# Two-layer local-attention stage: scores by halves, last feed-forward tiles side by side, statistics added on DVE, norms spread in two-byte parts

### What does this kernel compute?

```python
def _layer(x, wqkv, qs, ksc, wo, lg, lb, w1, b1, w2, b2):
    h = shift_token(x)
    q, k, v = split(h @ wqkv, 3)              # 8 heads of 64
    q, k = l2norm(q) * qs, l2norm(k) * ksc
    q, k = rotary_xpos(q, k)
    o = local_attention(q, k, v)
    x = x + o @ wo
    h = shift_token(x)
    mu, var = h.mean(-1), h.var(-1)
    h = (h - mu) / sqrt(var + 1e-05) * lg + lb
    a, g = split(h @ w1 + b1, 2)              # 682 each
    return x + (a * gelu(g)) @ w2 + b2

def local_attention(q, k, v):                 # windows of 128 queries, 256 keys
    ...
    mask = (i < j) | (i > j + WINDOW) | (j == -1)
    sim = where(mask, -max, sim)
    return softmax(sim) @ bv
```

### What does the change do?

- Scores: the 128 queries of a window are multiplied in two halves of 64, each with only the 192 keys that it can see, so each product uses 64 rows by 64 columns of PE in place of 64 by 128.
- Feed-forward: the sixth tiles of `a` and `g` (42 rows each) are put into one product of 128 columns, `a` at columns 0 to 41 and `g` at 64 to 105, from zero-padded weights of their own. In the second product the high and low part of the sixth hidden tile lie in one tile of 106 rows. DVE makes the low part of it, POOL no longer does.
- Layer norm: DVE adds the two tiles of 128 features before the mean, and the two tiles of squares before the variance; PE has one product for each statistic in place of two. The variance stands behind three projections in place of two; ACT's logarithm and exponential of the variance stand one copy later.
- Norms: ACT takes the exponential twice, once into two-byte floats and once into four-byte floats; DVE makes from both one two-byte tile that holds high parts in some rows and low parts in others; the spreading product is of two-byte floats.

```diff
@@ pe: spread_norms, scores
-                now(pe, rk_ready, n, 2 * half + 2)
+                now(pe, rk_split, n, half + 1)
...
-                    last = mm(ps[:, rk_banks(2 * half + t // 2).start + t % 2, :], spread[rows, :], rk[rows, half, :],
+                    last = mm(ps[:, rk_banks(2 * half + t // 2).start + t % 2, :], spread[rows, :], rk_parts[rows, :],
...
-                        last = mm(ps[:, score_bank(d, e), i * 2 * WINDOW:(i + 1) * 2 * WINDOW], q_hat[rows, p, w * P:(w + 1) * P],
-                                  kT[rows, p, w * P:w * P + 2 * WINDOW], start=True, stop=True)
+                        for half in range(2):
+                            queries = slice(half * HALF, (half + 1) * HALF)
+                            keys = slice(half * HALF, half * HALF + SEEN)
+                            last = mm(ps[queries, score_bank(d, e), i * 2 * WINDOW + keys.start:i * 2 * WINDOW + keys.stop],
+                                      q_hat[rows, p, w * P + queries.start:w * P + queries.stop],
+                                      kT[rows, p, w * P + keys.start:w * P + keys.stop], start=True, stop=True)
@@ pe: mean, variance
-                mm(ps[:, 0, :], mean_of[:, :], mid[:, 0, 1:CHUNK + 1], start=True, stop=False)
-                mm(ps[:, 0, :], mean_of[:, :], mid[:, 1, 0:CHUNK], start=False, stop=True).then_inc(mean_done.sem, 1)
+                mm(ps[:, 0, :], mean_of[:, :], mid_sum[:, :], start=True, stop=True).then_inc(mean_done.sem, 1)
...
-                now(pe, squares_ready, n)
-                mm(ps[:, 1, :], mean_of[:, :], squares[:, 0, :], start=True, stop=False)
-                mm(ps[:, 1, :], mean_of[:, :], squares[:, 1, :], start=False, stop=True).then_inc(var_done.sem, 1)
+                now(pe, squares_summed, n)
+                mm(ps[:, 1, :], mean_of[:, :], squares[:, 0, :], start=True, stop=True).then_inc(var_done.sem, 1)
@@ pe: feed_forward
+                now(pe, hidden_ready, n, FFT - 2)
+                up_product(LAST_BANK, lambda r, kt: w1_last[:, r, kt, :]).then_inc(both_done.sem, 1)
...
+                    now(pe, hh_hi, n)
+                    now(pe, last_lo, n)
+                    for r in (HI, LO):
+                        last = mm(ps[:, 6 + ot, :], w2_last[0:LAST_ROWS, r, ot * P:(ot + 1) * P], hh_last[0:LAST_ROWS, :],
+                                  start=False, stop=(r == LO))
@@ pe: turn
                 mean(n)
                 if more:
-                    project(n + 1, 0)
-                    project(n + 1, 1)
+                    for j in range(3):
+                        project(n + 1, j)
                 variance(n)
@@ dve
+            def split_norms(n, half):
+                now(dve, rk_ready, n, 3 * half + 3)
+                v.scalar_tensor_tensor(rk_parts[:, :], rk_parts[:, :], low_rows[:, 0:1], rk[:, half, :], ALU.mult, ALU.add)\
+                    .then_inc(rk_split.sem, 1)
...
                 with_sines(n + 1, 1)
+                split_norms(n + 1, 0)
                 rotate(n + 1, 0)
                 rotate(n + 1, 1)
                 scale_unit(n + 1, 0)
                 scale_unit(n + 1, 1)
                 with_cosines(n + 1, 2)
+                split_norms(n + 1, 1)
                 hidden_tile(n, 0)
...
-                hidden_tile(n, 5)
+                last_hidden_tile(n)
                 scale_unit(n + 1, 3)
+                last_low_part(n)
...
+                v.tensor_tensor(mid_sum[:, :], mid[:, 0, 1:CHUNK + 1], mid[:, 1, 0:CHUNK], ALU.add).then_inc(mid_ready.sem, 1)
...
+                now(dve, squares_ready, n)
+                v.tensor_tensor(squares[:, 0, :], squares[:, 0, :], squares[:, 1, :], ALU.add).then_inc(squares_summed.sem, 1)
@@ act: norms, order of the copies
+                    f(rk_parts[:, :], rk[:, half, :], ACT.Exp, scale=-0.5, bias=consts[:, 2:3]).then_inc(rk_ready.sem, 1)
+                    now(act, rk_ready, n, 3 * half + 2)
                     f(rk[:, half, :], rk[:, half, :], ACT.Exp, scale=-0.5, bias=consts[:, 2:3]).then_inc(rk_ready.sem, 1)
...
-                    if last_turn is not None and j == 1:
+                    if last_turn is not None and j == 2:
                         norm_scale(last_turn)
```

More of the change, by code:

```diff
@@ L22 @@
 AX = mybir.AxisListType.X
+AXES = mybir.AxisListType.XY
 P = 128
@@ L40 @@
 QK_SCALE = 8.0
+HALF = WINDOW // 2
+SEEN = WINDOW + HALF
 FF = 682
 FFT = -(-FF // P)
-FF_LAST = FF - (FFT - 1) * P
+FF_FULL = (FFT - 1) * P
+FF_LAST = FF - FF_FULL
 GATE_WEIGHTS = KT * HID + HID + HIDT * DIM
@@ L109, in dss_and_windows_and_decay @@
         m = {}
-        for engine in ("sp", "dve", "act", "pool"):
-            m[engine + "_turn"] = sem(engine + "_turn")
+        for engines in (("sp", "pe", "act"), ("dve", "pool")):
+            shared = sem("_".join(engines) + "_turn")
+            for engine in engines:
+                m[engine + "_turn"] = shared
         m["ps"] = ctx.enter_context(nc.psum_tensor("banks", [P, 8, 512], F32))
@@ L1105, in stage_windows @@
     EARLY = 4
+    LAST_BANK = 5
+    LAST_ROWS = HEAD + FF_LAST
     with ExitStack() as ctx:
@@ L1144, in stage_windows @@
         rs = sb("rs", [P, CHUNK])
+        mid_sum = rs
         wide = sb("wide", [P, 2 * DEEP, CHUNK])
@@ L1162, in stage_windows @@
         hidden = sb("hidden", [P, 2, CHUNK])
+        hh_last = sb("hh_last", [P, CHUNK], BF16)
+        w2_last = sb("w2_last", [P, 2, DIM], BF16)
+        last_cols = sb("last_cols", [P, FFT + 1])
+        w1_last = sb("w1_last", [P, 2, KT, P], BF16)
         with_cos = sb("with_cos", [P, TILE_SLOTS, CHUNK])
         rk = sb("rk", [P, 2, CHUNK])
-        spread = sb("spread", [P, P])
+        spread = sb("spread", [P, P], BF16)
         spread_cols = sb("spread_cols", [P, 2])
+        low_rows = sb("low_rows", [P, 1])
+        rk_parts = sb("rk_parts", [P, CHUNK], BF16)
         neg_q_col = sb("neg_q_col", [P, 1])
@@ L1281, in load_parts, with load_last @@
                 load(parts[:, :, first:end], m["next_layer"][:, :, first:end], signal_sem)
+            def load_last(layer, weights):
+                for kt in range(KT):
+                    for half in range(2):
+                        at = to_w1 + (2 * kt + half) * FF + FF_FULL
+                        load(w1_last[:, :, kt, half * HEAD:half * HEAD + FF_LAST], weights[:, :, at:at + FF_LAST], ffn_in.sem)
+                to = slice(to_w2 + (FFT - 1) * DIM, to_w2 + FFT * DIM)
+                for rows in (slice(0, FF_LAST), slice(HEAD, LAST_ROWS)):
+                    load(w2_last[rows, :, :], weights[0:FF_LAST, :, to], ffn_in.sem)
+                load(last_cols[HEAD:LAST_ROWS, :], a["layer_cols"][layer, 0:FF_LAST, 11:18],
+                     ffn_in.sem)
             def load_rope(turn, chunk):
@@ L1316, in _ @@
             exchange_halves(0)
+            sp.wait_ge(made, EDGES)
+            load_last(0, parts)
             with sp.Fori(1, CHUNKS) as n:
@@ L1467, in mean, with up_product @@
                 now(pe, s_masked, n)
-                mm(ps[:, 0, :], mean_of[:, :], mid[:, 0, 1:CHUNK + 1], start=True, stop=False)
-                mm(ps[:, 0, :], mean_of[:, :], mid[:, 1, 0:CHUNK], start=False, stop=True).then_inc(mean_done.sem, 1)
+                mm(ps[:, 0, :], mean_of[:, :], mid_sum[:, :], start=True, stop=True).then_inc(mean_done.sem, 1)
             def variance(n):
-                now(pe, squares_ready, n)
-                mm(ps[:, 1, :], mean_of[:, :], squares[:, 0, :], start=True, stop=False)
-                mm(ps[:, 1, :], mean_of[:, :], squares[:, 1, :], start=False, stop=True).then_inc(var_done.sem, 1)
+                now(pe, squares_summed, n)
+                mm(ps[:, 1, :], mean_of[:, :], squares[:, 0, :], start=True, stop=True).then_inc(var_done.sem, 1)
             def feed_forward(n, layer, next_made):
+                def up_product(bank, weights):
+                    for kt in range(KT):
+                        last = product_of_parts(nc, ps[:, bank, :], lambda r: weights(r, kt), lambda r: normed[:, r, kt, :],
+                                                start=(kt == 0), stop=(kt == KT - 1))
+                    return last
                 now(pe, normed_ready, n)
                 pe.wait_ge(ffn_in.sem, layer)
-                for j in range(FFT):
-                    rows = P if j < FFT - 1 else FF_LAST
+                for j in range(FFT - 1):
                     if j >= 2:
@@ L1487, in feed_forward @@
                         else:
-                            now(pe, rk_ready, next_made, 3)
+                            now(pe, rk_ready, next_made, 4)
                     for bank, first, done in ((2 + j % 2, FF, g_done), (4 + j % 2, 0, a_done)):
@@ L1496, in feed_forward @@
                             now(pe, hidden_ready, n, j - 1)
[L1497 to L1501, removed]
+                        at = first + j * P
+                        up_product(bank, lambda r, kt: w1[:, r, kt, at:at + P]).then_inc(done.sem, 1)
```

(96 more changed lines are left out.)

26 lines of the change are left out of this document (16 added, 10 removed).

### Where does the old version spend its time?

The page is one execution under the profiler, slowest core; times in us unless marked ns, Lnnn a source line. Parts: engine busy times, 40 slices in busy tenths (PEclk is TensorE's granted clock), DMA queues, the critical chain, the costliest instruction groups (busy, mean ns, idle before and its releaser), DMA issues. The chain is left out here.

```text
span 1936.2 us, 32989 instructions
## 1 busy us (share of the span) xinstructions
PE 1756.5 (91%) x10180; PEld 925.7 (48%) x10296; DVE 1245.7 (64%) x2763; ACT 1101.5 (57%) x2406; POOL 595.2 (31%) x807
## 2 busy tenths in 40 slices
PE   3579999769999999999999999999999999767996
PEld 3444444334545445454454545545455454423665
DVE  8654544265765857658576585765857657427986
ACT  4733434346665666656665566655666556426773
POOL 1536757321423314133151331413324132220000
PEclk9889999879999999999999999999999999879998
DMA  3643131332120211202122231120211201043110
GB/s 104 184 126 99 49 99 45 95 66 45 22 65 4 61 43 22 63 2 65 42 57 55 68 66 38 27 52 13 65 33 33 44 21 44 1 104 63 44 44 33
DMA packets 74619, 106.74 MB, mean 55 GB/s; under 512 B 8512, under 2 KB 50240, under 8 KB 74304
## 3 DMA queue, kind: packets, MB, share of 16 engines
q1 hardware_dynamic: 72384, 101.82, 20.6%
q0 software_dynamic: 2176, 4.19, 1.4%
HBM read 57.53 MB, written 14.90 MB: 37 GB/s over the span
## 5 line engine op out<-in xcount | busy, mean ns | idle before, releaser
L1864 ACT ACTIVATE norm_work<-masked,neg_top 128x256 f32<-128x256 f32 x512 | 254.5, 499 | 151.5 <-DVE neg_top L1684 82.4
L1964 POOL TENSOR_SCALAR norm_work<-norm_work,inv_sums 128x256 f32<-128x256 f32 x512 | 248.0, 497 | 277.4 <-DVE inv_sums L1692 277.4
L1973 POOL TENSOR_TENSOR wide<-hidden,wide 128x512 bf16<-128x512 f32 x96 | 126.1, 1320 | 581.9 <-ACT wide L1902 581.9
L1684 DVE CUSTOM_DVE_ANT_0 masked<-banks,mask 128x256 f32<-128x256 f32 x496 | 187.7, 418 | 55.9 <-PE banks L1401 54.9
L95 PE MATMUL banks<-oT,layer_parts 128*128 128x512 bf16 (+1 forms) x495 | 189.4, 383 | 5.7 <-DVE oT L1744 4.6
L96 PE MATMUL banks<-oT,layer_parts 128*128 128x512 bf16 (+1 forms) x497 | 189.4, 381 | 2.5 <-DVE oT L1703 1.7
L97 PE MATMUL banks<-oT,layer_parts 128*128 128x512 bf16 (+1 forms) x497 | 189.4, 381 | 0.8
L1418 PE MATMUL banks<-ident,norm_work 128*128 128x128 f32 x1024 | 155.5, 284 | 24.9 <-ACT wide L1871 14.5
L1401 PE MATMUL banks<-kT,q_hat 64*128 64x256 f32 x1024 | 147.5, 408 | 6.2 <-DVE kT L1636 6.2
L1418 PEld LDWEIGHTS banks<-ident,norm_work 128*128 128x128 f32 x1024 | 110.3, 142 | 81.8 <-POOL norm_work L1964 44.6
L1434 PE MATMUL banks<-wide,V 128*64 128x128 f32 x2048 | 143.8, 280 | 0.0
(11 more groups left out here) (321 smaller groups left out, 3596.3 us busy)
## 6 DMA issues: line engine op xcount, KB each, us to landing
halves_swapped<-raw SPq DMA_DIRECT2D x256, 128.0 KB, 2.3
rope<-in_rope SPq DMA_DIRECT2D x64, 256.0 KB, 5.0
late<-in_weights SPq DMA_DIRECT2D x16, 523.0 KB, 5.1
next_layer<-late SPq DMA_DIRECT2D x16, 261.5 KB, 3.7
tk_x<-in_x SPq DMA_DIRECT2D x8, 512.0 KB, 4.1
layer_parts<-lags SPq DMA_DIRECT2D x8, 512.0 KB, 7.8
gate_branch<-ACC SPq DMA_DIRECT2D x8, 512.0 KB, 3.2
x_rows<-in_x SPq DMA_DIRECT2D x8, 512.0 KB, 4.6
```

What stands on the lines that cost most here:

```text
L1684: v.tensor_tensor_reduce(masked(u, e), ps[:, bank, at:at + 2 * WINDOW], mask_first[:, :] if first and w == 0 else mask[:, :], 1.0, -MASKED ...
L1864: f(probs[:, u % (DEEP + 1), e, :], masked(u, e), ACT.Exp, scale=-1.0, bias=neg_top[:, u % DEEP, e:e + 1], accum_out=sums[:, w, h:h + 1]). ...
L1964: g.tensor_scalar(probs[:, u % (DEEP + 1), e, :], probs[:, u % (DEEP + 1), e, :], inv_sums[:, w, 2 * p + e:2 * p + e + 1], 1.0, ALU.mult, ...
L1973: g.tensor_tensor(hh[0:rows, LO, j, :], hidden[0:rows, j % 2, :], hh[0:rows, HI, j, :], ALU.subtract)\
```

### How long did it take before?

| | |
|---|---|
| median of 3 runs | 1940.13 us (1938.51 to 1940.45) |
| the profiled execution | 1938.04 us, its span 1936.2 us |
| busy over the span | PE 91%, DVE 64%, ACT 57%, POOL 31% |
| busy from 500 to 1600 us (inside the two layers) | PE 1072.9 of 1100 us, DVE 740.4, ACT 677.8, POOL 335.0; granted clock 1.00 |

### What happened to the run time?

About level: a run takes 0.32% more time than it did.

The changed kernel takes 1945.52 us (median of 9 runs, 1941.37 to 1952.11) against 1939.76 us (9 runs, 1936.53 to 1941.28): a ratio of 1.0032, 95% interval 1.0019 to 1.0045. It is slower by 0.3%, where 1902 us was predicted.

A forecast was written before the change was run, and what follows sets the result against it. PE was taken to bound the kernel inside the layers; it saves 6.0 us a turn, about 3.5 return as waits, 2.5 stay, 40 us in 16 turns: 1902 us, 8 times in 10 between 1876 and 1928.

The forecast's parts named there:

- The step that failed: Whole turn: PE saves 6.0 us, about 3.5 come back as waits, 2.5 stay, 40 us in 16 turns.
- The norms: Norm spreads: two-byte products take 0.4 us, not 1.14, saving 1.4 us a turn; PE waits about 2.5 us at the first.
- The other three parts: Savings a turn: statistics 1.7 us, sixth up tiles 1.3, second product 0.4, scores 1.2; waits 0.4 at mean, 0.5 in feed-forward.
- PE's work would fall by about 6 us a turn: PE, all parts of a turn: dropped or cheaper products save 6.0 us before any waits.
- a pair of score units: Attention scores: a pair falls from about 1.06 to 0.9 us with four quadrants at once, 1.2 us saved a turn.
- The waits that had a price: PE waits a turn: about 2.5 us at the first spread, 0.4 at the mean, some 0.5 in the feed-forward.
- The norms' price: First spread: second exponential (0.6 us) and DVE's split (0.7) stand before it, PE comes 2 us earlier, waits about 2.5.
- ACT is close behind PE: Attention: ACT nearly keeps PE's pace; named among the reasons for 3.5 us coming back, without a size of its own.
- PE's savings behind the hidden tile: Feed-forward and attention, a turn: sixth up tiles save 1.3 us, second product 0.4, score pairs 1.2.
- the statistics' 1.7 us: Layer norm: mean and variance each drop one product of 0.86 us, 1.7 us a turn together.
- 0.6 us of wait at one place: First spread of the norms: the second exponential on ACT, 0.6 us, stands before it.
- The rival named for the slow side: Attention scores: halves run two quadrants at a time, a pair takes 1.5 us, 3.5 more a turn, about 1955; slower: 0.09.

### Why was the prediction wrong?

The main cause: making the low part of the norms costs more than the other three parts of the change bring. It takes a second exponential on ACT in each half of the norms and a split on DVE, and these stand in the chain that leads from layer norm to the first hidden tile of the feed-forward. With the norms alone put back as they were, the changed kernel took 1903.61 us in place of 1945.52; with the norms alone changed, the kernel before took 1973.01 us in place of 1938.26.

The step that failed: of about 6.0 us that PE saves in a turn, about 3.5 us were to come back as waits, so that 2.5 us a turn, 40 us in 16 turns, would stay. In one usual turn of the profile PE's idle time rose from 1.7 to 7.8 us, so 6.1 us came back, and PE's clock fell besides. By parts, in the prediction's own terms:

- The norms were to save 1.4 us and to make PE wait 2.5 us at the first spread: 1.1 us a turn lost, about 18 us. They cost 42 us.
- The other three parts were to save 4.6 us and to cost waits of 0.9 us: 3.7 us a turn, about 59 us. With the norms as before they brought 35 us (1938.26 to 1903.61).

So about half of the miss lies in each. Point by point:

- That PE's work would fall by about 6 us a turn was right, and rather too low: a pair of score units fell from 1.06 to 0.82 us and not to the estimated 0.9, so 1.9 us a turn (8 x 0.24) in place of 1.2. By the mean's product (0.86 us for 512 columns) eight products of 192 columns would take an estimated 2.6 us one after another and 1.3 us two at a time; 0.82 us means that more than two of the four quadrants run at once. The Trainium skill, "TensorEngine Tiling (Array Packing)", "Key Properties", says that tiles of the array work independently; the trace agrees.
- The waits that had a price came nearly as forecast: 2.5 us at the first spread of the norms (2.16 measured), 0.4 at the mean (0.33), 0.5 in the feed-forward (0.62).
- The norms' price left out that the second half's extra exponential stands on the way to the first hidden tile. Behind the first spread follow a projection on PE, its copy on ACT, the second half's squares, the second half's norms with one more exponential, the load of ACT's table, the first gelu and that tile. So the wait of 2.16 us, less 0.74 for the shorter first spread, plus 0.75 for the second exponential, makes 2.2 us; the shorter second spread, the other half of the 1.4 us, brings nothing on this way. Measured from the last sum of the output product with the input, the tile came after 24.99 us, and after 22.77 us with the norms as before: 2.2 us, or 35 of the 41.9 us in 16 turns. Over the 15 turns of the two profiled executions this part of a turn makes 42 of the 44 us of difference, the turns in which the clock fell behind the first spread included.
- The other three parts had no price for the start of attention. The prediction said that ACT is close behind PE there, and counted nothing; PE waited 1.23 and 1.37 us for POOL and DVE, and with the norms as before still 0.75 and 1.36 us. From the first hidden tile DVE works without a gap to the first mask of the scores, 14.96 us; in the kernel before it had 1.10 us of slack there, waiting for PE. So PE's savings behind the hidden tile (1.3, 0.4 and 1.9 us) shortened that part of a turn from 57.7 to 56.3 us and no more, with the norms as before and the clock up. Ahead of the hidden tile the statistics' 1.7 us lost 0.33 us at the mean and 0.68 us, which had no price either, at the first sum of squares, where PE waits for ACT's copy; 0.7 us stayed (23.46 to 22.77). Together that is 2.1 us a turn (81.1 to 79.1) of about 5.3 saved. That DVE's pace is what holds PE back in attention is read from the traces: no run made DVE's work there lighter, and the three parts were not run one by one.
- The terms of the norms are told apart by runs. With the two-byte spread, one exponential and no split, which leaves out the low parts, the kernel took 1892.28 us, so the cheaper spread itself gains 11 us over the four-byte one, and making the low parts costs 53. One more exponential alone, beside the four-byte spread, took it from 1903.61 to 1927.14 us: 23.5 us, where the prediction priced only 0.6 us of wait at one place. With the first split put ahead of the sines in DVE's order the change took 1929.53 us, so its place behind them costs 16 us. What the split costs in all was not run by itself; if the two add, 53 less 23.5 leaves about 30.
- The clock was not in the prediction. In the profiled execution it fell to 1.2 GHz for some microseconds about once in a turn, 4 times behind the first spread and 11 times at the start of attention. With PE kept busy in these waits by products that nobody reads, it fell in two turns only and the kernel took 1935.61 us, so the clock is worth about 10 us. A turn with the drop at the start of attention took 81.8 us and one without 81.2; with the drop behind the first spread it took up to 83.8. The Trainium skill, "TensorE: Matmul & The Clock Gate", "HAM oscillation — how this bites in real kernels", describes a loop that lets PE wait in each pass and pays the lower clock each time; this trace agrees, though PE waits here for DVE and POOL, and there for transfers.
- The rival named for the slow side, halves of scores that run two at a time, did not happen. Its sum does not give the stated 1955 us either: 4.8 us saved, 3.5 us waited and 3.5 us more for the scores are 2.2 us more a turn, about 1975 us. The time came out slower by another way, one that the prediction had in hand and priced too low.

### What carries over to other kernels?

A unit that is busy nearly all the time is only the bound as long as the chain beside it has slack, here 1.10 us on DVE at the first mask: before work is moved from it to other engines, look at whether the moved work lies in the chain that this unit will next wait for. The price of a new step is not only the wait where it is first met: follow it to the next place where an engine that has no gaps picks it up, here the first hidden tile, and take the delay there times the turns. A cheaper operation on the bound engine is worth its saving (here 11 us) only if what prepares it is off that chain (here 53 us).

### What did the runs show that was not expected?

- PE's clock fell after waits that were short and broken up: 1.23 and 1.37 us with 0.65 us of work between. It fell also behind a single wait of 2.2 us at the first spread in some turns (2.19 and 2.25 us), and did not in others with the same wait (2.16 to 2.22 us). With the norms alone on the kernel before, behind waits of 1.9 us, it fell in about every third turn.
- The length of a turn follows the first hidden tile closely over the runs: the rest of a turn behind it was 57.7 us in the kernel before, 57.1 with the norms alone added to it, and 56.1 to 57.0 us in most turns of all the others, while the tile came 22.0 to 25.4 us after the last sum.
- An exponential of 128 x 512 took 0.72 us on ACT whether it wrote two-byte or four-byte floats; the prediction had 0.6.
